# Two graph layers on Trainium2: first x rows loaded, small scalings moved from POOL to DVE, six final norms moved from DVE to POOL, and all engine orders rewritten

## The chip, the cores and the metric

The kernel runs on the 8 cores of one Trainium2 chip. Each core works on one of the 8 batch elements, and no core talks to another. A core has five engines with queues of their own: TensorE (PE, with its weight loads shown as PEld), VectorE (DVE), ScalarE (ACT), GpSimd (POOL) and SyncE (SP, which here only issues DMAs). Each takes its instructions in the order in which they are written, and they meet at semaphores. The metric is the time of one execution in microseconds (us) on the slowest core; smaller is better.

## The reference

```python
def _L0_gnn_ref(x, a, kernel):
    t = jnp.einsum('bnm,bmf->bnf', a, x)
    out = jax.nn.relu(jnp.einsum('bnf,fd->bnd', t, kernel))
    mask = (jnp.sum((x != 0).astype(jnp.float32), axis=-1, keepdims=True) > 0).astype(jnp.float32)
    return out * mask

def _L1_gnn_ref(x, adj, W):
    deg = jnp.sum(adj, axis=-1, keepdims=True)
    agg = jnp.einsum('bij,bjf->bif', adj, x) / jnp.maximum(deg, 1e-6)
    cat = jnp.concatenate([x, agg], axis=2)
    return jax.nn.relu(jnp.einsum('bnf,of->bno', cat, W))

x = _layernorm(x + _L0_gnn_ref(x, adj, L0_gnn_kernel), axis=-1)
x = _layernorm(x + _L1_gnn_ref(x, adj, L1_gnn_W), axis=-1)
```

The shapes are x (8, 1024, 256), adj (8, 1024, 1024), the first layer's kernel (256, 256) and W (256, 512), all float32.

## The kernel before

On a core the 1024 rows are 8 tiles of 128. Layer 0 first forms y = x * kernel (four pairs of tiles, `project_y`, `project_y_heads`, `project_y_rests`, from a transposed copy `xt_in` of x) and then aggregates adj * y tile by tile. Layer 1 projects the normalised rows x1 of a tile with both halves of W at once (`project_uz`: u for the row itself, z for its neighbours) and aggregates adj * z. To keep float32 accuracy with fast matmuls, adj, y, W, x1 and z are split into a high and a low fp16 part: a tile of layer 0 is then 8 matmuls each of `high_y_high`, `high_y_low` and `low_y_high`, and a block (i, k) of `aggregate1` is three matmuls. Tile 0 of layer 0 is done in plain float32 (`aggregate_plain`), so that it needs no split.

Splitting a tile of adj needs a power of two that fits it. ACT takes the absolute values and their row sums (`abs_adj`, L574), PE adds the sums over the partitions with a matrix `down` and then adds a tiny constant `least` in a second matmul (`sum_magnitudes`, L302 and L303), DVE turns the sum into a scale (`set_scale`, L713), POOL forms the high part (`adj_high`, L193) and DVE the low part (`adj_low`, L729). The same holds for W (`abs_w`, `w_high`, `w_low`) and for y, whose scale `y_s` comes from the sums of all four pieces of `xt_in` (`abs_x`, `sum_x`, `end_sum_x`, `scale_of_y`) and from the largest element of the kernel (`top_of_k`, `top_across`, `top_of_tops`, `row_of_top`, `top_everywhere`, `square_of_top`).

`units(i)` and `epsilon(i)` on POOL (L199, L204) form the scale of a whole tile and its epsilon, one column each. ACT scales x by the unit (`x_scaled`, L604), DVE adds it to the aggregate (`add_x`), takes statistics (`sums`, `variance`), ACT takes the root, DVE inverts it (`inverse_root`), POOL normalises (`norm0`, L209, with the mean negated by DVE in `negate_mean`). Then x1 is split (`x1_high` on ACT, `x1_low` on DVE), transposed by a DMA from SP (L166) and projected. For tiles 0 and 1 x is not loaded early: PE transposes it back from `xt_in` (`transpose_x`, L391) into a PSUM bank, whose reuse by tile 2 has to wait for both readers. At the end DVE does `divide`, `residual`, `sums`, `variance`, `inverse_root` and `norm1` of every tile; the last tile is cut into three parts of columns. SP stores tiles 0 to 3, 4 and 5, 6, and 7.

The order on every engine is written out by hand, one long list each. PE begins with 20 warm-up matmuls on zeros (L429). SP loads the kernel, four pieces of `xt_in`, adj tiles 0 to 3, W, adj tile 4, the whole of x, and adj tiles 5 to 7, in this order.

## Time and profile before

| | us |
|---|---|
| median of 3 runs | 76.7 (76.4 to 79.2) |
| the profiled execution's own time | 76.84 |
| its span on the slowest core, core 3 (all cores: 73.1 to 74.1) | 74.1 |
| PE busy | 67.1 |
| DVE busy | 50.9 |
| ACT busy | 34.9 |
| POOL busy | 25.8 |

The span runs from the first to the last instruction of a core; 2.7 us of the execution lie around it. A busy time is the time in which at least one instruction of an engine was under way; since matmuls are pipelined, an instruction's duration is longer than its step to the next one, and a PE that is always busy can still be slowed by small gaps. Steps are read from start to start. Timelines give start, duration (of a merged row: of the group), engine, line, operation, names and count; behind it stands in brackets what ended an idle time.

### The profile page before, as it was taken

The page shows a single profiled execution, that of the slowest core. Times are in us where ns is not written, and L with a number is a line of the kernel's source. Part 1 is how long each engine was busy: PE and PEld are TensorE (multiplying, and loading weights), DVE is VectorE, ACT ScalarE, POOL GpSimd, SP SyncE. Part 2 cuts the span into 40 slices and gives each one's busy share as a digit, 9 for nine tenths or more (in the row PEclk, how much of TensorE's full clock was granted, in tenths as well). Part 3 has the DMA queues.
Part 4 walks back from the last instruction along what each step waited for, and adds up shares of the span by engine and source line. Part 5 has one row for each costly group of instructions (what it writes and reads, how often), then busy time and mean ns, then how long its engine had stood idle before and what let it go on. Part 6 is the DMA issues. An engine that isn't in the chain of part 4 may idle for free.

```text
span 74.1 us, 1610 instructions; the slowest of 8 cores (73.1 to 74.1 us)
## 1 busy us (share of the span) xinstructions
PE 67.1 (91%) x578; PEld 53.7 (73%) x578; DVE 50.9 (69%) x161; ACT 34.9 (47%) x83; POOL 25.8 (35%) x47
## 2 busy tenths in 40 slices
PE   4997599998999999999999999999999999999600
PEld 3784479986888888577877776657578888889500
DVE  0062047898599769999699668762031999997970
ACT  6260572995948897279803554444240023040110
POOL 5000330008999970699999209200000000000000
PEclk9999999999999999999999999999999999999996
DMA  0897999999999863000203033370000000008412
GB/s 7 268 145 207 277 283 312 343 352 303 332 285 347 310 131 73 9 9 16 55 0 71 5 69 73 67 78 5 0 0 0 0 9 0 0 0 274 150 53 93
DMA packets 7096, 9.28 MB, mean 125 GB/s; under 512 B 4656, under 2 KB 4912, under 8 KB 6960
## 3 DMA queue, kind: packets, MB, share of 16 engines
q1 hardware_dynamic: 7088, 9.18, 44.6%
q8 instruction: 4, 0.07, 0.5%
q14 instruction: 4, 0.03, 0.3%
HBM read 7.08 MB, written 1.05 MB: 110 GB/s over the span
## 4 chain that ended last, share of the span: by engine, by line
PE 74%; DMA 9%; DVE 9%; POOL 2%; issue 1%; SPq 1%; ACT 0%; DVEq 0%; POOLq 0%
PE agg_ps L337 9%; DMA xt_in<-xt 9%; PE agg_ps L349 9%; PE agg_ps L343 8%; PE uz_ps L410 5%; PE uz_ps L404 5%; PE uz_ps L403 5%; PE agg_ps L371 4%; PE agg_ps L370 4%; PE agg_ps L372 4%; PE uz_ps L255 3%; DVE y_l L723 3%; PE tr_ps L370 2%; PE sum_ps L371 2%; PE tr_ps L372 2%; PE tr_ps L371 2%
## 5 line engine op out<-in xcount | busy, mean ns | idle before, releaser
L614 ACT ACTIVATE std<-moments,eps 128x1 f32<-128x1 f32 x16 | 4.7, 293 | 20.8 <-DVE moments L756 20.8
L193 POOL TENSOR_SCALAR adj_h<-adj_in,scale 128x1024 f16<-128x1024 f32 x8 | 8.9, 1114 | 9.0 <-DVE scale L713 8.9
L729 DVE SCALAR_TENSOR_TENSOR adj_l<-adj_in,scale,adj_h 128x1024 f16<-128x1024 f32 x8 | 10.2, 1276 | 0.2 <-POOL adj_h L193 0.2
L574 ACT ACTIVATE adj_l<-adj_in 128x1024 bf16<-128x1024 f32 x8 | 8.3, 1041 | 0.0
L349 PE MATMUL agg_ps<-y_h,adj_l 128*128 128x257 f16 x56 | 8.1, 273 | 0.0
L337 PE MATMUL agg_ps<-y_h,adj_h 128*128 128x257 f16 x56 | 7.7, 273 | 0.2 <-POOL adj_h L193 0.2
L209 POOL TENSOR_SCALAR x<-pre,less_mean,rstd 128x256 f32<-128x256 f32 x8 | 6.5, 818 | 3.9 <-DVE rstd L764 2.8
L343 PE MATMUL agg_ps<-y_l,adj_h 128*128 128x256 f16 x56 | 7.7, 272 | 0.0
L782 DVE SCALAR_TENSOR_TENSOR z_l<-uz_ps,z_h 128x256 f16<-128x256 f32 x8 | 3.4, 419 | 5.5 <-ACT z_h L623 5.4
L371 PE MATMUL agg_ps<-z_l,adj_h 128*128 128x256 f16 x24 | 6.5, 273 | 0.0
L372 PE MATMUL agg_ps<-z_h,adj_l 128*128 128x256 f16 x24 | 6.5, 273 | 0.0
L370 PE MATMUL agg_ps<-z_h,adj_h 128*128 128x256 f16 x24 | 6.5, 272 | 0.0
L337 PEld LDWEIGHTS agg_ps<-y_h,adj_h 128*128 128x128 f16 x56 | 5.2, 97 | 1.7 <-POOL adj_h L193 0.6
L751 DVE BATCH_NORM_STATS2 stats<-pre 128x6 f32<-128x256 f32 x15 | 6.2, 419 | 0.1
L404 PE MATMUL uz_ps<-w_h,x1t 128*128 128x512 f16 x16 | 6.1, 379 | 0.0
L403 PE MATMUL uz_ps<-w_h,x1t 128*128 128x512 f16 x16 | 6.1, 379 | 0.0
L343 PEld LDWEIGHTS agg_ps<-y_l,adj_h 128*128 128x128 f16 x56 | 5.3, 97 | 0.9
L349 PEld LDWEIGHTS agg_ps<-y_h,adj_l 128*128 128x128 f16 x56 | 5.3, 98 | 0.7
L623 ACT ACTIVATE z_h<-uz_ps 128x256 f16<-128x256 f32 x8 | 3.0, 381 | 5.7 <-PE uz_ps L410 5.7
L255 PE MATMUL uz_ps<-k_in,xt_in 128*128 128x256 f32 x16 | 4.3, 392 | 1.3 <-DMA xt_in<-xt 1.3
L429 PE MATMUL agg_ps<-warm 128*128 128x256 f16 x20 | 4.0, 391 | 1.1 <-DVE warm L884 1.1
L410 PE MATMUL uz_ps<-w_l,x1t 128*128 128x512 f16 x16 | 4.8, 379 | 0.0
(130 smaller groups left out, 168.2 us busy)
## 6 DMA issues: line engine op xcount, KB each, us to landing
adj_in<-adjt SPq DMA_DIRECT2D x8, 512.0 KB, 12.4
xt_in<-xt SPq DMA_DIRECT2D x4, 256.0 KB, 6.5
x_in<-x SPq DMA_DIRECT2D x1, 1024.0 KB, 15.5
w_in<-w SPq DMA_DIRECT2D x1, 512.0 KB, 11.6
out<-res SPq DMA_DIRECT2D x1, 512.0 KB, 3.4
k_in<-k SPq DMA_DIRECT2D x1, 256.0 KB, 2.8
out<-res SPq DMA_DIRECT2D x1, 256.0 KB, 2.7
out<-res SPq DMA_DIRECT2D x2, 128.0 KB, 1.9
```

The costliest lines, as they stand in the source:

```text
L193: nc.gpsimd.tensor_scalar(adj_h[:, i], adj_in[:, i], col(scale, i), 1.0, ALU.mult, ALU.mult).then_inc(adjh_ready, 1)
L337: nc.tensor.matmul(agg_ps[i % 3][:, 0:F + 1], adj_block(adj_h, i, k), y_h[:, k, 0:F + 1], start=(k == 0), stop=False)
L343: nc.tensor.matmul(agg_ps[i % 3][:, 0:F], adj_block(adj_h, i, k), y_l[:, k], start=False, stop=False)
L349: last = nc.tensor.matmul(agg_ps[i % 3][:, 0:F + 1], adj_block(adj_l, i, k), y_h[:, k, 0:F + 1], start=False, stop=(k == T - 1))
L370: nc.tensor.matmul(bank[:, 0:F], adj_block(adj_h, i, k), z_h[:, k], start=(k == 0), stop=False)
L371: nc.tensor.matmul(bank[:, 0:F], adj_block(adj_h, i, k), z_l[:, k], start=False, stop=False)
L372: last = nc.tensor.matmul(bank[:, 0:F], adj_block(adj_l, i, k), z_h[:, k], start=False, stop=(k == T - 1))
L403: nc.tensor.matmul(uz_ps[i % 2][:], x1t[:, i, 0, k], w_h[:, k], start=(k == 0), stop=False)
L404: nc.tensor.matmul(uz_ps[i % 2][:], x1t[:, i, 1, k], w_h[:, k], start=False, stop=False)
L410: last = nc.tensor.matmul(uz_ps[i % 2][:], x1t[:, i, 0, k], w_l[:, k], start=False, stop=(k == FT - 1))
L574: nc.scalar.activation(adj_l[:, i].bitcast(bf16), adj_in[:, i], ACT.Abs, accum_out=col(mag, i)).then_inc(mag_ready[i], 1)
L729: nc.vector.scalar_tensor_tensor(adj_l[:, i], adj_in[:, i], col(scale, i), adj_h[:, i], ALU.mult, ALU.subtract).then_inc(adjl_ready, 1)
```

## The change

- x of tiles 0 and 1 is loaded by a DMA of its own ahead of W (`x_first`), the rest of x where x was loaded. `transpose_x` goes, with its waits; `add_x_first` and `x_scaled(1)` read the loaded x.
- The tiny constant of `sum_magnitudes` is put by POOL into one extra column of `adj_in` and `w_in` (both padded by 16), which `abs_adj` and `abs_w` sum with the rest, so that a column takes one matmul and not two.
- `units` and `epsilon` are on DVE instead of POOL, and `norm0` subtracts the mean itself, so that `negate_mean` goes.
- `norm1` of tiles 0 to 5 is on POOL (`first_out`), of tiles 6 and 7 on DVE as before. v shares its buffer with pre0.
- 17 warm-ups instead of 20.
- The orders of PE, ACT, DVE and POOL are new lists. On PE `top_across` and `top_everywhere` come before pair 1 of y; tile 0's plain aggregation comes in two runs, and tile 1's three groups are no longer mixed with tile 2's; tile 7 of layer 0 begins before tile 6 has ended. On DVE `set_scale(6)`, `set_scale(7)` and `adj_low(0)` stand earlier, and the second layer's tail is rewritten.

```diff
-    WARM_UPS = 20
+
+    PAD = 16
+    WARM_UPS = 17
...
-        adj_in = sb("adj_in", [P, T, N])
-        adj_h, adj_l = sb("adj_h", [P, T, N], fp16), sb("adj_l", [P, T, N], fp16)
+        adj_in = sb("adj_in", [P, T, N + PAD])
+        adj_h, adj_l = sb("adj_h", [P, T, N], fp16), sb("adj_l", [P, T, N + PAD], fp16)
...
-        u, v, pre1, res = sb("u", [P, T, F]), sb("v", [P, T, F]), sb("pre1", [P, T, F]), sb("res", [P, T, F])
+        u, v, pre1, res = sb("u", [P, T, F]), pre0, sb("pre1", [P, T, F]), sb("res", [P, T, F])
...
             for i in range(4):
                 load_adj(i)
-            sp.dma_start(w_in[:], w1).then_inc(w_loaded, 16)
+            sp.dma_start(x_in[:, 0:PER], x[:, 0:PER]).then_inc(x_first, 16)
+            sp.dma_start(w_all, w1).then_inc(w_loaded, 16)
             load_adj(4)
-            sp.dma_start(x_in[:], x).then_inc(x_loaded, 16)
+            sp.dma_start(x_in[:, PER:T], x[:, PER:T]).then_inc(x_loaded, 16)
             for i in range(5, T):
                 load_adj(i)
...
             for first, end in STORES:
-                sp.wait_ge(out_ready, end)
+
+                sp.wait_ge(first_out if end <= POOL_NORMS else out_ready, end if end <= POOL_NORMS else end - POOL_NORMS)
                 sp.dma_start(out[:, first:end], res[:, first:end]).then_inc(stored, 16)
...
-            nc.gpsimd.memset(least[:], LEAST / P).then_inc(consts, 1)
+            nc.gpsimd.memset(adj_in[:, :, N:N + 1], LEAST / P).then_inc(least_ready, 1)
+            nc.gpsimd.memset(w_in[:, FT * 2 * F:FT * 2 * F + 1], LEAST / P).then_inc(least_ready, 1)
...
-            nc.gpsimd.memset(col(eps0, 0), LN_EPS / X1_UP ** 2).then_inc(eps0_ready, 1)
+            nc.gpsimd.memset(col(eps0, 0), LN_EPS / X1_UP ** 2).then_inc(eps0_first, 1)
...
                 pool.wait_ge(scale_ready[i], 1)
-                nc.gpsimd.tensor_scalar(adj_h[:, i], adj_in[:, i], col(scale, i), 1.0, ALU.mult, ALU.mult).then_inc(adjh_ready, 1)
-
-            def units(i):
-
-                pool.wait_ge(ys_ready, 1)
-                pool.wait_ge(scale_ready[i], 1)
-                nc.gpsimd.tensor_scalar(col(up, i), col(scale, i), y_s[:], 1.0, ALU.mult, ALU.mult).then_inc(up_ready, 1)
-
-            def epsilon(i):
-
-                pool.wait_ge(up_ready, i)
-                nc.gpsimd.tensor_scalar(col(eps0, i), col(up, i), col(up, i), LN_EPS / X1_UP ** 2, ALU.mult, ALU.mult).then_inc(eps0_ready, 1)
+                nc.gpsimd.tensor_scalar(adj_h[:, i], adj_in[:, i, 0:N], col(scale, i), 1.0, ALU.mult, ALU.mult).then_inc(adjh_ready, 1)
 
             def norm0(i):
                 pool.wait_ge(rstd_ready[0], i + 1)
-                pool.wait_ge(less_ready, i + 1)
-                nc.gpsimd.tensor_scalar(x1[:, i], pre0[:, i], col(less_mean, i), rstd[:, 0, i:i + 1], ALU.add, ALU.mult).then_inc(x1_ready, 1)
+                nc.gpsimd.tensor_scalar(x1[:, i], pre0[:, i], moments[:, 0, i, 0:1], rstd[:, 0, i:i + 1], ALU.subtract, ALU.mult).then_inc(x1_ready, 1)
+
+            def norm1(i):
+                pool.wait_ge(rstd_ready[1], i + 1)
+                nc.gpsimd.tensor_scalar(res[:, i], pre1[:, i], moments[:, 1, i, 0:1], rstd[:, 1, i:i + 1], ALU.subtract, ALU.mult).then_inc(first_out, 1)
 
...
             xt_round(0)
             xt_round(1)
             adj_high(1)
-            units(1)
-            epsilon(1)
             adj_high(2)
-            units(2)
-            units(3)
             adj_high(3)
             norm0(0)
-            epsilon(2)
-            epsilon(3)
+            adj_high(4)
+            adj_high(5)
+            adj_high(6)
             norm0(1)
-            adj_high(4)
-            units(4)
-            adj_high(5)
+            adj_high(7)
             norm0(2)
-            adj_high(6)
-            units(5)
-            epsilon(4)
             norm0(3)
-            epsilon(5)
-            units(6)
-            units(7)
-            adj_high(7)
-            epsilon(6)
             norm0(4)
-            epsilon(7)
+            adj_high(0)
             norm0(5)
             norm0(6)
-            adj_high(0)
             norm0(7)
+            norm1(0)
+            norm1(1)
+            norm1(2)
+            norm1(3)
+            norm1(4)
+            norm1(5)
 
...
-                nc.tensor.matmul(col(sum_ps, c), down[:], col(mag, c), start=True, stop=False)
-                nc.tensor.matmul(col(sum_ps, c), down[:], least[:], start=False, stop=True).then_inc(sum_done[c], 1)
+                nc.tensor.matmul(col(sum_ps, c), down[:], col(mag, c), start=True, stop=True).then_inc(sum_done[c], 1)
...
-            def transpose_x(i):
-
-                pe.wait_ge(xt_loaded[i // PER], 16)
-                pe.wait_ge(ident_ready, 1)
-                for k in range(FT):
-                    last = nc.tensor.transpose(x_ps[:, i, k * P:(k + 1) * P], xt_in[:, i // PER, k, i % PER * P:(i % PER + 1) * P], ident[:])
-                last.then_inc(xtr_done, 1)
-
...
+            top_across()
             project_y(0, 0)
-            top_across()
             project_y(0, 1)
+            top_everywhere()
             project_y(1, 0)
-            transpose_x(0)
-            top_everywhere()
             project_y(1, 1)
+            project_y_heads(2, 0)
             sum_x(0)
             sum_x(1)
-            project_y_heads(2, 0)
-            transpose_x(1)
             sum_x(2)
-            project_y_rests(2, 0)
             sum_x(3)
             end_sum_x()
+            project_y_heads(3, 0)
+            project_y_rests(2, 0)
             project_y_heads(2, 1)
-            project_y_rests(2, 1)
-            project_y_heads(3, 0)
             project_y_rests(3, 0)
             project_y_heads(3, 1)
+            project_y_rests(2, 1)
             project_y_rests(3, 1)
             sum_rows(0)
-            aggregate_plain(0, 4)
-            sum_magnitudes(1)
             sum_rows(1)
             sum_rows(2)
             sum_rows(3)
             sum_rows(4)
+            aggregate_plain(0, 2)
             sum_rows(5)
+            sum_magnitudes(1)
             sum_rows(6)
             sum_rows(7)
-            aggregate_plain(4, 6)
-            high_y_high(1, 0, 4)
+            aggregate_plain(2, 8)
+            high_y_high(1, 0, 2)
             sum_magnitudes(2)
-            aggregate_plain(6, 8)
-            high_y_high(1, 4, 8)
+            high_y_high(1, 2, 8)
+            high_y_low(1, 0, 8)
             sum_magnitudes(3)
-            high_y_low(1, 0, 8)
-            low_y_high(1, 0, 2)
-            high_y_high(2, 0, 4)
-            low_y_high(1, 2, 8)
-            high_y_high(2, 4, 8)
-            high_y_low(2, 0, 4)
+            low_y_high(1, 0, 8)
+            high_y_high(2, 0, 8)
+            high_y_low(2, 0, 8)
             sum_magnitudes(T)
-            high_y_high(3, 0, 8)
-            high_y_low(2, 4, 8)
-            high_y_low(3, 0, 4)
+            high_y_high(3, 0, 4)
             low_y_high(2, 0, 4)
             sum_magnitudes(4)
...
+                act.wait_ge(least_ready, 2)
                 with nc.allow_low_precision("a bound from above that only sets a power of two"):
-                    nc.scalar.activation(adj_l[:, i].bitcast(bf16), adj_in[:, i], ACT.Abs, accum_out=col(mag, i)).then_inc(mag_ready[i], 1)
+                    nc.scalar.activation(adj_l[:, i, 0:N + 1].bitcast(bf16), adj_in[:, i, 0:N + 1], ACT.Abs, accum_out=col(mag, i)).then_inc(mag_ready[i], 1)
...
             abs_x(0)
             abs_x(1)
-            keep_y(0)
             abs_x(2)
             abs_x(3)
+            keep_y(0)
             y_high(0)
+            abs_adj(1)
             y_high(1)
             y_high(2)
-            abs_adj(1)
             y_high(3)
             abs_adj(2)
+            relu_first()
+            abs_adj(3)
             x_scaled(1)
-            abs_adj(3)
-            relu_first()
+            root(0, 0)
             abs_w()
-            root(0, 0)
             abs_adj(4)
...
-            def negate_mean(i):
-                dve.wait_ge(moments_ready[0], i + 1)
-                nc.vector.tensor_scalar(col(less_mean, i), moments[:, 0, i, 0:1], -1.0, None, ALU.mult).then_inc(less_ready, 1)
+            def units(i):
+
+                dve.wait_ge(ys_ready, 1)
+                dve.wait_ge(scale_ready[i], 1)
+                nc.vector.tensor_scalar(col(up, i), col(scale, i), y_s[:], None, ALU.mult).then_inc(up_ready, 1)
+
+            def epsilon(i):
+
+                dve.wait_ge(up_ready, i)
+                nc.vector.tensor_scalar(col(eps0, i), col(up, i), col(up, i), LN_EPS / X1_UP ** 2, ALU.mult, ALU.mult).then_inc(eps0_ready, 1)
 
...
+            invert_w()
+            add_x(2)
             adj_low(4)
             w_low()
             set_scale(5)
-            add_x(2)
+            sums(0, 1)
+            units(4)
+            epsilon(2)
+            set_scale(6)
...
             residual(1)
             sums(1, 0)
+            divide(2)
             sums(1, 1)
-            divide(2)
             variance(1, 0)
             residual(2)
+            divide(3)
+            sums(1, 2)
+            divide(4)
+            residual(3)
             inverse_root(1, 0)
-            sums(1, 2)
             variance(1, 1)
-            divide(3)
+            residual(4)
             variance(1, 2)
-            residual(3)
+            sums(1, 3)
+            divide(5)
+            residual(5)
             inverse_root(1, 1)
-            sums(1, 3)
-            norm1(0)
-            norm1(1)
+            sums(1, 4)
+            sums(1, 5)
+            variance(1, 3)
+            divide(6)
             inverse_root(1, 2)
-            divide(4)
-            residual(4)
-            norm1(2)
-            sums(1, 4)
-            divide(5)
-            variance(1, 3)
-            residual(5)
+            residual(6)
+            inverse_root(1, 3)
+            sums(1, 6)
             variance(1, 4)
-            inverse_root(1, 3)
-            sums(1, 5)
-            norm1(3)
+            variance(1, 5)
+            variance(1, 6)
+            divide_part(0)
+            residual_part(0)
             inverse_root(1, 4)
-            variance(1, 5)
-            norm1(4)
+            divide_part(1)
+            sums_part(0)
             inverse_root(1, 5)
-            divide(6)
-            norm1(5)
-            residual(6)
-            divide_part(0)
-            sums(1, 6)
-            residual_part(0)
-            divide_part(1)
-            variance(1, 6)
-            sums_part(0)
             divide_part(2)
             residual_part(1)
             residual_part(2)
```

The new list of DVE between its shown parts goes on in the same way; per instruction it is that of before with `units(1)` to `units(7)`, `epsilon(1)` to `epsilon(7)` put in and `negate_mean` taken out. In `aggregate1` of PE the blocks of tiles 0 to 5 are the same 48 in another order, with (6, 0 to 7) and the three parts of tile 7 last, as before.

## Rows read from the trace of the kernel before

**Rows 1.** The page, core 3: engine busy times, and the chain that ended last by engine.
```profile
PE 67.1 (91%) x578; PEld 53.7 (73%) x578; DVE 50.9 (69%) x161; ACT 34.9 (47%) x83; POOL 25.8 (35%) x47
...
PE 74%; DMA 9%; DVE 9%; POOL 2%; issue 1%; SPq 1%; ACT 0%; DVEq 0%; POOLq 0%
```

**Rows 2.** Waits of PE, core 3: for whom, us in total, times, longest.
```profile
PE uz_ps L255 <- DMA xt_in<-xt: 1.3, 1, 1.3
...
PE agg_ps L337 <- POOL adj_h L193: 0.2, 1, 0.2
```

**Rows 3.** Timeline of PE, core 3, from the second piece of x on.
```profile
8.21 1.13 PE L255 MATMUL uz_ps<-k_in,xt_in 128*128 128x256 f32 x4 [1.30 <-DMA xt_in<-xt]
9.18 0.38 PE L391 MATMUL agg_ps<-ident,xt_in 128*128 128x128 f32 x2
9.49 0.48 PE L422 MATMUL agg_ps<-k_row,ones_row 1*128 1x128 f32 x2
9.90 1.13 PE L255 MATMUL uz_ps<-k_in,xt_in 128*128 128x256 f32 x4
```

**Rows 4.** Busy by stretch, core 3: length, PE, PEld, DVE, ACT, POOL, granted clock, DMA.
```profile
57.10:66.90 9.80, 9.80 (x93) 8.79 (x92) 9.52 (x35) 2.13 (x7) 0.00 (x0) 1.00 0.01 2
66.90:69.70 2.80, 2.74 (x72) 2.62 (x69) 2.48 (x9) 0.15 (x1) 0.00 (x0) 1.00 0.86 281
```

**Rows 5.** Timeline of DVE, core 3, the second layer's tail.
```profile
57.22 0.48 DVE L820 SCALAR_TENSOR_TENSOR v<-sum_ps,rdeg,u 128x256 f32<-128x256 f32 x1 [1.56 <-PE sum_ps L372]
...
58.01 0.75 DVE L825 SCALAR_TENSOR_TENSOR pre<-v,x 128x256 f32<-128x256 f32 x2
58.68 0.74 DVE L751 BATCH_NORM_STATS2 stats<-pre 128x6 f32<-128x256 f32 x2
59.34 0.47 DVE L820 SCALAR_TENSOR_TENSOR v<-tr_ps,rdeg,u 128x256 f32<-128x256 f32 x1
59.73 0.17 DVE L756 BATCH_NORM_AGGREGATE moments<-stats 128x2 f32<-128x6 f32 x1
59.84 0.42 DVE L825 SCALAR_TENSOR_TENSOR pre<-v,x 128x256 f32<-128x256 f32 x1
...
71.40 0.41 DVE L768 TENSOR_SCALAR res<-pre,moments,rstd 128x256 f32<-128x256 f32 x1
```

**Rows 6.** Stores of the page: KB each, us from issue to landing.
```profile
out<-res SPq DMA_DIRECT2D x1, 512.0 KB, 3.4
...
out<-res SPq DMA_DIRECT2D x2, 128.0 KB, 1.9
```

**Rows 7.** Timeline of PE, core 3, one pair of magnitude sums and two groups.
```profile
18.41 0.17 PE L302 MATMUL sum_ps<-mag,down 128*128 128x1 bf16 x1
18.44 0.16 PE L303 MATMUL sum_ps<-least,down 128*128 128x1 bf16 x1
...
27.19 1.05 PE L337 MATMUL agg_ps<-y_h,adj_h 128*128 128x257 f16 x8
28.08 1.03 PE L343 MATMUL agg_ps<-y_l,adj_h 128*128 128x256 f16 x8
```

**Rows 8.** Timeline of PE, the warm-ups of core 3.
```profile
1.06 4.02 PE L429 MATMUL agg_ps<-warm 128*128 128x256 f16 x20 [1.06 <-DVE warm L884]
```

**Rows 9.** Timeline of DVE, core 3, low parts of adj and W.
```profile
27.18 1.28 DVE L729 SCALAR_TENSOR_TENSOR adj_l<-adj_in,scale,adj_h 128x1024 f16<-128x1024 f32 x1
28.39 1.27 DVE L734 SCALAR_TENSOR_TENSOR w_l<-w_in,scale,w_h 128x1024 f16<-128x1024 f32 x1
...
38.68 1.27 DVE L729 SCALAR_TENSOR_TENSOR adj_l<-adj_in,scale,adj_h 128x1024 f16<-128x1024 f32 x1
```

**Rows 10.** Timeline of POOL, core 3, two first norms.
```profile
38.79 1.59 POOL L209 TENSOR_SCALAR x<-pre,less_mean,rstd 128x256 f32<-128x256 f32 x1
...
44.42 0.55 POOL L209 TENSOR_SCALAR x<-pre,less_mean,rstd 128x256 f32<-128x256 f32 x1 [2.21 <-DVE rstd L764]
```

**Rows 11.** Timeline of PE on core 1, its first projection.
```profile
5.30 1.60 PE L255 MATMUL uz_ps<-k_in,xt_in 128*128 128x256 f32 x4
```

339 lines of the change are left out of this document (171 added, 168 removed).

## The prediction, made before the result was known

> **What bounds the kernel now.** I read the page first: PE is busy for 67.1 of 74.1 us on core 3, and the chain that ended last is PE for 74% of its length, DMA 9%, DVE 9% [rows 1]. So the kernel is a string of matmuls with a head that waits for data and a tail that follows the last matmul. The waits of PE come next: behind the warm-ups it waits twice only, 1.3 us for the second piece of x and 0.2 us for the first high part of adj [rows 2]. From 8.21 us, when that piece lands, PE is never idle for long, and its last matmul ends in the stretch from 66.90 to 69.70 us, of which it fills 2.74 us, so at 69.64 [rows 3, 4]. DVE then finishes: its last norm starts at 71.40 and takes 0.41 us, to 71.81, which is 2.2 us behind PE [rows 5]. The last store takes 1.9 us from issue to landing [rows 6], and this makes the 74.1. Hence a saving counts if PE does not do the work after 8.21 us, or if PE does it while it waits before 8.21; work of DVE, ACT or POOL counts only where its result comes later than PE wants it, or behind 69.64.
>
> **What leaves PE's path.** (a) Two pairs of transposes. The first stands at 9.18 and the next instruction starts at 9.49, 0.31 us; by columns it is less: four projections of 256 columns in float32 take from 8.21 to 9.18, 0.24 us each, so two of 128 columns take 0.24 us [rows 3]. Two pairs are 0.5 to 0.6 us. (b) `top_everywhere` stands at 9.49 and what follows at 9.90, 0.41 us [rows 3]; the new order puts it ahead of pair 1, where PE had 1.3 us of idle time [rows 2]. That needs its row of the kernel's top early: `top_across` now comes before the first projection, so it is there. (c) Nine second matmuls of the magnitude sums: 18.41 to 18.44, 0.03 us each [rows 7], 0.27 us. The extra column costs ACT one element in 1025, nothing. (d) The wait of 0.2 us for the first high part [rows 2]: the scale of y comes earlier because ACT sums all four pieces before it copies pair 0, ACT does adj 1 before pairs 1 to 3, and PE now does all of tile 0's plain aggregation before it wants that high part, so I take the whole 0.2 as gained. Together 0.55 + 0.41 + 0.27 + 0.2 = 1.4 us.
>
> **The warm-ups.** Twenty of them take from 1.06 to 5.08 us [rows 8]; three fewer end some 0.6 us sooner. On core 3 this is worth nothing, as the piece of x that lands at 8.21 is behind them. On a core where that piece lands early the three may be worth their time, while (b) is worth nothing there, since PE has no idle time to put it in; the two differ by 0.2 us, so cores of both kinds gain about the same.
>
> **What is added or moved, at no cost.** The x of two tiles is one more DMA ahead of W and adj 4. It brings 256 KB forward, as much as half of W, which moves both later by some 1.0 us (stores of 512 and 128 KB land 1.5 us apart, 384 KB for 1.5 us [rows 6]; an estimate for loads). The rest of x lands when it did. ACT reaches W behind two tiles of magnitudes, so W's new landing is still ahead of it. DVE gets seven units and seven epsilons and loses eight negated means; a one-column operation steps by 0.1 us (59.73 to 59.84) [rows 5], so this is 0.6 us more spread over 30 us. POOL loses 14 small operations and is rarely wanted before it is ready.
>
> **New waits.** This is where I expect to lose something, since the middle lists are cut close. Steps of 8 matmuls take 0.89 us (27.19 to 28.08) [rows 7], and a low part of adj or of W 1.2 us of DVE (27.18 to 28.39) [rows 9]. Between the end of tile 2 and `sum_magnitudes(6)`, which needs `set_scale(5)`, PE has four such groups, 3.56 us. DVE does in that time a degree, a unit, an inverse (0.1 each), `add_x` (0.4, as a divide), two low parts (2.4) and a scale (0.15), 3.25 us and a hand-over of some 0.2: a margin of 0.1. The same count gives no margin at `sum_magnitudes(3)` (ACT: relu of tile 0, then adj 3, against 16 matmuls of PE), at the low part of tile 5, and at z of tile 2, whose DVE list stands behind `adj_low(0)`, which waits for POOL. Each can cost between nothing and 0.3 us. I take 0.1 at each of the four, 0.4 us; the bounds are 0 and 1.2. Where PE is held up there, all later work moves with it.
>
> **The tail.** In the new order tile 0 of layer 1 is complete 21 blocks of three matmuls before the last tile's parts begin: 63 steps of 0.11 are 7.0 us, and part 0 ends half of the last 2.8 us later, so 8.4 us after tile 0. Until then DVE has 7 divides at 0.39 (59.34 to 59.73), 7 residuals at 0.34 (58.01 to 58.68 for two), 7 sums at 0.33, 7 variances at 0.11 and 4 inverse roots at 0.1 [rows 5]: 2.7 + 2.4 + 2.3 + 0.8 + 0.4 = 8.6 us. DVE is 0.2 us late at part 0 and has until part 2, 1.4 us later, with 1.0 us of work: it is level again. With the six norms still on it, 6 x 0.33 = 2 us more, it would not be. So the tail stays at 2.2 us behind PE: no gain, no loss (bounds: 0.2 gained, 0.4 lost).
>
> On POOL a norm takes 0.55 us alone and 1.59 us beside a low part of adj on DVE, which takes 1.27 [rows 9, 10]. In the tail no DVE instruction is longer than 0.5 us. Norms 2 to 5 follow `divide(6)`: tile 6 is complete 2.8 us ahead of PE's end, 69.64 - 1.0 - 2.8 = 65.8, and with a hand-over of 0.2 and the divide of 0.4 they begin at 66.4. Norm 5 has its root two short instructions behind part 1's divide, at about 68.8, and is done at 69.4. The store of 4 and 5 goes out ahead of the last norm on DVE (71.8 - 1.0 = 70.8), and that of tiles 0 to 3, 3.4 us from issue to landing [rows 6], goes out near 67.8 and lands at 71.2. So the last store of 1.9 us still sets the end.
>
> **The sum.** 1.4 - 0.4 = 1.0 us less: 76.84 - 1.0 = 75.8 us for the profiled execution. It lies 0.14 us above the median of 76.7, so the forecast is 75.7.
>
> **Rivals.** *The waits eat the gain* (27%). DVE has 50.9 us of work [rows 1] in an order where PE often needs the last result, and if the four places cost 0.25 each, 1.0 in all, the time is 76.3. For it: the margins above; against it: PE waited nowhere in the middle before. *No new wait* (19%): the full 1.4 us, and DVE 0.1 to 0.2 sooner at the end, gives 75.1. *Slower: the norms on POOL* (4%). If each of norms 2 to 5 took 1.59 us as beside a low part [rows 10], they would end at 66.4 + 6.4 = 72.8, and the store of 4 and 5 and the two behind it in SP's order would end 2.0 us later than forecast plus two issues of 0.35: 78.4. It decides from 1.1 us a norm on (66.4 + 4 x 1.1 = 70.8). Against it: the slow norm lay beside one long DVE instruction, and here they are short. The Trainium skill, GPSIMD Engine Reference, section Specifications, says that GpSimd shares its SBUF interfaces with VectorE and contends with instructions that have two SBUF inputs; a residual is one, and held up by one of them each (0.42 us) a norm would take 1.0 us. By that the sum is still the same. *Slower: the clock* (2%). On core 1 the first four projections took 1.60 us at 5.30 [rows 11], against 1.13 us at 8.21 on core 3 [rows 3]: some cores reach the upper level (2.4 GHz) later, though the granted clock reads 1.00 in [rows 4]. If with fewer warm-ups y were done at 1.2 GHz, up to 4 us would be added. The forecast has what is left, 48%.
>
> **Range and chances.** 2% of 76.7 is 1.5 us, about what this kernel's runs can tell from no change. The forecast's own range is 75.3 to 76.2. To hold 8 in 10 it takes in most of *the waits* and *no new wait*: 75.0 to 76.7. Faster by over 2% means under 75.2: *no new wait*, 0.19, and 0.01 of the forecast's edge, 0.20. Slower by over 2% is the last two rivals, 0.06. The rest is 0.74.
>
> **What would show it.** In the changed kernel's trace: no L391-like transposes and one matmul for each magnitude sum; pair 3 of y done about 1 us earlier counted from the landing of piece 1; PE's waits, which list the four places if they cost; PE's last matmul near 68.6 on a core like core 3; the last norm on DVE 2.2 us behind it; POOL's second norms at 0.55 to 1.0 us; the last store still the one of 128 KB after DVE. The prediction is wrong if PE's waits add up to over 1 us, if DVE enters the parts more than 0.5 us late, or if POOL's last norm comes behind DVE's.

## The result, and the profile after

The changed kernel takes 81.45 us (median of 4 runs, 81.4 to 82.35) where the kernel before takes 76.55 (median of 4, 75.66 to 79.2): 1.071 times as long, with a 95% interval of 1.058 to 1.084. It is slower by 4.9 us. The profiled execution took 81.5 us, and its slowest core, now core 6, has a span of 79.7 us (all cores: 78.0 to 79.7) against 74.1. Some executions of any version fall in a slower state, which the medians count and the ratios leave out, and of "transposes back" below, whose profiled execution was such a one, only cores 1 to 6 are read.

The page of the changed kernel, core 6: busy time by engine, the chain that ended last, and three groups of POOL (busy us, mean ns of one). POOL is in the chain for 18%, where it was 2% [rows 1].

```profile
PE 67.4 (85%) x562; PEld 53.1 (67%) x562; DVE 49.5 (62%) x161; ACT 35.7 (45%) x83; POOL 30.6 (38%) x40
...
DVE 21%; DMA 20%; POOL 18%; PE 13%; SPq 8%; ACT 5%; issue 5%; POOLq 2%; DVEq 0%; ACTq 0%
...
L202 POOL TENSOR_SCALAR adj_h<-adj_in,scale 128x1024 f16<-128x1024 f32 x8 | 9.7, 1219 | 13.9 <-DVE scale L691 13.9
L206 POOL TENSOR_SCALAR x<-pre,moments,rstd 128x256 f32<-128x256 f32 x8 | 10.7, 1340 | 7.6 <-DVE rstd L749 7.6
L210 POOL TENSOR_SCALAR res<-pre,moments,rstd 128x256 f32<-128x256 f32 x6 | 7.6, 1280 | 15.0 <-DVE rstd L749 15.0
```

A norm of 256 columns (L206, L210) takes as long as the high part of 1024 columns of adj (L202). Before it took 0.55 us when nothing was beside it [rows 10].

Timeline of the changed kernel, core 6: three first norms, the last matmul of PE, the last norm of DVE, the second norms of POOL and the stores.

```profile
31.94 1.21 POOL L206 TENSOR_SCALAR x<-pre,moments,rstd 128x256 f32<-128x256 f32 x1
...
49.58 2.42 POOL L206 TENSOR_SCALAR x<-pre,moments,rstd 128x256 f32<-128x256 f32 x2 [1.77 <-DVE rstd L749]
...
66.69 1.38 POOL L210 TENSOR_SCALAR res<-pre,moments,rstd 128x256 f32<-128x256 f32 x1 [14.69 <-DVE rstd L749]
68.40 6.25 POOL L210 TENSOR_SCALAR res<-pre,moments,rstd 128x256 f32<-128x256 f32 x5 [0.32 <-DVE rstd L749]
...
71.36 0.19 PE L372 MATMUL agg_ps<-z_h,adj_l 128*128 128x64 f16 x1
...
73.44 0.67 DVE L753 TENSOR_SCALAR res<-pre,moments,rstd 128x256 f32<-128x256 f32 x1
...
72.26 3.72 SPq L179 DMA_DIRECT2D out<-res  x4
```

Its last stores (KB each, us from issue to landing), which took 1.9 before [rows 6]:

```profile
out<-res SPq DMA_DIRECT2D x2, 128.0 KB, 3.8
```

And of the kernel before, core 3, two rows that the tail is measured against: PE's last matmul and the four stores.

```profile
69.44 0.19 PE L383 MATMUL agg_ps<-z_h,adj_l 128*128 128x64 f16 x1
...
66.16 6.01 SPq L171 DMA_DIRECT2D out<-res  x4
```

These rows close the account of the 5.6 us between the spans. PE's last matmul starts at 71.36 instead of 69.44: 1.9 us. DVE's last norm starts 2.08 us behind it instead of 1.96, and takes 0.67 instead of 0.41 [rows 5]: 0.4 (it runs beside a norm of POOL; on core 0 it takes 0.41, and there POOL's last five take 6.39 us instead of 6.25). DVE is then done at 74.11, but POOL only at 68.40 + 6.25 = 74.65, and SP's list puts the store of tiles 4 and 5 ahead of the two last: the last store leaves at 72.26 + 3.72 = 75.98, 1.87 us behind DVE, where it left at 72.17, 0.36 us behind DVE (71.81): 1.5. It lands 3.7 us later instead of 1.9: 1.8. The sum is 5.6.

What holds PE up: its waits on core 6, which were the two of [rows 2]. L359 is the first matmul of a block of the second layer, L295 a magnitude sum. By their places in PE's list the sums are those of W (at 22.34 us) and adj 4 (24.41), the blocks those that need z of tile 2 (46.32) and of tile 4 (53.30).

```profile
PE agg_ps L359 <- DVE z_l L767: 0.9, 1, 0.9
PE sum_ps L295 <- ACT adj_l L550: 0.9, 1, 0.9
PE tr_ps L359 <- DVE z_l L767: 0.6, 1, 0.6
PE sum_ps L295 <- ACT w_l L556: 0.6, 1, 0.6
```

The waits for z stand on all eight cores (1.5 to 1.9 us in all). Those for the magnitudes differ: 1.0 to 1.5 us on cores 1, 3, 5 and 6, at most 0.4 on 0, 2, 4 and 7. The loads of the two kinds of core differ too. Stretch of 14 to 18 us: length, busy PE, PEld, DVE, ACT, POOL, granted clock, DMA share, GB/s; first core 6, then core 7.

```profile
14.00:18.00 4.00, 4.00 (x31) 3.34 (x30) 3.85 (x10) 3.23 (x7) 1.11 (x1) 1.00 0.92 143
```

```profile
14.00:18.00 4.00, 4.00 (x31) 3.33 (x30) 3.84 (x9) 3.01 (x7) 1.11 (x1) 1.00 1.02 384
```

In this stretch cores 1, 3, 5 and 6 got 126 to 143 GB/s and the others 349 to 384, one of each pair (0,1), (2,3), (4,5), (6,7). Before, all eight had 316 to 351. The DMA engines count as busy for 92% of the time at 143 GB/s, so it is not that nothing was asked of them.

So three things were open: why a norm on POOL costs 1.21 us, why one core of each pair loads slowly, and why the last store takes twice as long.

### The profile page after: what moved, and what is told of

It reads as the page before. It is cut to its first block, busy times and chain, and to the rows that moved or that the text cites. A ratio compares the mean times of both kernels' runs of the same rounds, so it can differ in the third digit from the quotient of the medians.

```text
span 79.7 us, 1570 instructions; the slowest of 8 cores (78.0 to 79.7 us)
## 1 busy us (share of the span) xinstructions
PE 67.4 (85%) x562; PEld 53.1 (67%) x562; DVE 49.5 (62%) x161; ACT 35.7 (45%) x83; POOL 30.6 (38%) x40
## 4 chain that ended last, share of the span: by engine, by line
DVE 21%; DMA 20%; POOL 18%; PE 13%; SPq 8%; ACT 5%; issue 5%; POOLq 2%; DVEq 0%; ACTq 0%
DMA adj_in<-adjt 20%; POOL x L206 8%; POOL res L210 6%; POOL adj_h L202 4%; DVE adj_l L707 4%; SPq L157 3%; DVE pre L803 3%; DVE pre L808 3%; DVE x_parts L763 2%; SPq L154 2%; ACT x_parts L597 2%; DVE stats L729 2%; PE uz_ps L385 2%; PE uz_ps L391 2%; PE uz_ps L384 2%
## 5 line engine op out<-in xcount | busy, mean ns | idle before, releaser
L202 POOL TENSOR_SCALAR adj_h<-adj_in,scale 128x1024 f16<-128x1024 f32 x8 | 9.7, 1219 | 13.9 <-DVE scale L691 13.9
L206 POOL TENSOR_SCALAR x<-pre,moments,rstd 128x256 f32<-128x256 f32 x8 | 10.7, 1340 | 7.6 <-DVE rstd L749 7.6
L210 POOL TENSOR_SCALAR res<-pre,moments,rstd 128x256 f32<-128x256 f32 x6 | 7.6, 1280 | 15.0 <-DVE rstd L749 15.0
L550 ACT ACTIVATE adj_l<-adj_in 128x1025 bf16<-128x1025 f32 x8 | 8.4, 1054 | 1.6 <-DMA adj_in<-adjt 1.6
L338 PE MATMUL agg_ps<-y_h,adj_l 128*128 128x257 f16 x56 | 7.6, 273 | 0.0
L359 PE MATMUL agg_ps<-z_h,adj_h 128*128 128x256 f16 x24 | 6.5, 273 | 0.9 <-DVE z_l L767 0.9
L597 ACT ACTIVATE x_parts<-x 128x256 f16<-128x256 f32 x8 | 3.3, 410 | 6.3 <-POOL x L206 6.3
L763 DVE TENSOR_TENSOR x_parts<-x,x_parts 128x256 f16<-128x256 f32 x8 | 3.4, 423 | 4.4 <-ACT x_parts L597 4.4
```

What stands on the lines that cost most here:

```text
L202: nc.gpsimd.tensor_scalar(adj_h[:, i], adj_in[:, i, 0:N], col(scale, i), 1.0, ALU.mult, ALU.mult).then_inc(adjh_ready, 1)
L206: nc.gpsimd.tensor_scalar(x1[:, i], pre0[:, i], moments[:, 0, i, 0:1], rstd[:, 0, i:i + 1], ALU.subtract, ALU.mult).then_inc(x1_ready, 1)
L210: nc.gpsimd.tensor_scalar(res[:, i], pre1[:, i], moments[:, 1, i, 0:1], rstd[:, 1, i:i + 1], ALU.subtract, ALU.mult).then_inc(first_out, 1)
L338: last = nc.tensor.matmul(agg_ps[i % 3][:, 0:F + 1], adj_block(adj_l, i, k), y_h[:, k, 0:F + 1], start=False, stop=(k == T - 1))
L359: nc.tensor.matmul(bank[:, 0:F], adj_block(adj_h, i, k), z_h[:, k], start=(k == 0), stop=False)
L550: nc.scalar.activation(adj_l[:, i, 0:N + 1].bitcast(bf16), adj_in[:, i, 0:N + 1], ACT.Abs, accum_out=col(mag, i)).then_inc(mag_ready[i], 1)
```

## Experiments

### Four forms of the norm: is it the operator or the operand?

The change altered two things in `norm0`: the operator (add a negated mean, now subtract the mean) and the operand (a column of `less_mean`, now a column of `moments`).

```diff
-                nc.gpsimd.tensor_scalar(x1[:, i], pre0[:, i], col(less_mean, i), rstd[:, 0, i:i + 1], ALU.add, ALU.mult).then_inc(x1_ready, 1)
+                mean = moments[:, 0, i, 0:1] if i in (2, 3, 6, 7) else col(less_mean, i)
+                op = ALU.subtract if i in (1, 3, 5, 7) else ALU.add
+                nc.gpsimd.tensor_scalar(x1[:, i], pre0[:, i], mean, rstd[:, 0, i:i + 1], op, ALU.mult).then_inc(x1_ready, 1)
```

> The kernel before, with four forms of norm0 on POOL by tile: tiles 0 and 4 add the negated mean (as before), 1 and 5 subtract the negated mean, 2 and 6 add the mean itself, 3 and 7 subtract the mean itself (as the changed kernel does). Tiles 1, 2, 5 and 6 so compute x plus mean and not x minus mean. Theory A, the operator is slow on POOL: the odd tiles take 1.21 us, the even ones 0.55 where no long DVE instruction lies beside them. Theory B, the operand is slow (a column of the moments array, whose neighbour DVE has just written, and not a column of its own): tiles 2, 3, 6, 7 take 1.21 us. Theory C, both are innocent and the 1.21 us come from what runs beside them in the changed kernel: no form differs from 0.55.

Timelines of POOL and, for two low parts of adj, of DVE, core 1: the norms of tiles 0 to 7 in order. Odd tiles subtract; tiles 2, 3, 6 and 7 read `moments`.

```profile
22.47 0.55 POOL L211 TENSOR_SCALAR x<-pre,less_mean,rstd 128x256 f32<-128x256 f32 x1
...
24.72 1.22 POOL L211 TENSOR_SCALAR x<-pre,less_mean,rstd 128x256 f32<-128x256 f32 x1
...
31.58 0.55 POOL L211 TENSOR_SCALAR x<-pre,moments,rstd 128x256 f32<-128x256 f32 x1 [0.60 <-DVE rstd L766]
...
33.75 1.27 DVE L731 SCALAR_TENSOR_TENSOR adj_l<-adj_in,scale,adj_h 128x1024 f16<-128x1024 f32 x1
33.94 2.17 POOL L211 TENSOR_SCALAR x<-pre,moments,rstd 128x256 f32<-128x256 f32 x1
...
38.91 1.28 DVE L731 SCALAR_TENSOR_TENSOR adj_l<-adj_in,scale,adj_h 128x1024 f16<-128x1024 f32 x1
39.10 1.51 POOL L211 TENSOR_SCALAR x<-pre,less_mean,rstd 128x256 f32<-128x256 f32 x1
...
41.87 1.21 POOL L211 TENSOR_SCALAR x<-pre,less_mean,rstd 128x256 f32<-128x256 f32 x1 [1.02 <-DVE less_mean L762]
...
44.62 0.55 POOL L211 TENSOR_SCALAR x<-pre,moments,rstd 128x256 f32<-128x256 f32 x1 [1.54 <-DVE rstd L766]
...
46.24 1.39 POOL L211 TENSOR_SCALAR x<-pre,moments,rstd 128x256 f32<-128x256 f32 x1
```

With nothing long beside it, an add takes 0.55 with either operand. A subtract of `less_mean` takes 1.21 or 1.22; the one of `moments` took 1.39 here, and 1.21 in the changed kernel. It is the operator alone. Beside a low part of adj on DVE, the add of tile 4 takes 1.51 and the subtract of tile 3 2.17: the hold-up of 0.96 comes on top of either (both norms start 0.19 us behind the low part). The Trainium skill, GPSIMD Engine Reference, section Specifications, says that GpSimd's SBUF interfaces are shared with VectorE, with contention when a VectorE instruction has two SBUF inputs. The trace agrees: it explains the 1.59 of [rows 10], and not the 1.21.

### The norms with add: both, the first alone, the second alone

The changed kernel with a column of DVE that negates the mean (14 of them, one column each), and with add on POOL, in both norms or in one (the edit of the first norm is shown):

```diff
-                nc.gpsimd.tensor_scalar(x1[:, i], pre0[:, i], moments[:, 0, i, 0:1], rstd[:, 0, i:i + 1], ALU.subtract, ALU.mult).then_inc(x1_ready, 1)
+                pool.wait_ge(less_ready, i + 1)
+                nc.gpsimd.tensor_scalar(x1[:, i], pre0[:, i], col(less_mean, i), rstd[:, 0, i:i + 1], ALU.add, ALU.mult).then_inc(x1_ready, 1)
```

> The changed kernel with norm0 and norm1 on POOL adding a mean that DVE negates (14 one-column operations of 0.1 us more on DVE), else the same orders. Theory A (price of the subtracting form): 14 norms of 0.55 in place of 1.22 us; the last matmul comes 1 to 2 us sooner, since x1 of a tile is 0.67 us earlier in the chain that PE waits for, and the POOL chain of norms 2 to 5 behind divide(6) shrinks by 2.7 us: 76 to 77 us in all, PE's waits for z under 0.5 us. Theory D (the orders themselves are bad, the norms only fill slack): 80 to 81 us.

> The changed kernel with only norm0 adding a negated mean. Theory A: the middle is repaired and the tail not. PE's last matmul 1 to 2 us sooner, all of it kept at the end, since the tail hangs on divide(6), which moves too: 79.5 to 80.5 us. If norm0's 0.67 us were hidden it would stay at 81.5.

> The changed kernel with only norm1 on POOL adding a negated mean. Theory A: the tail is repaired and the middle not: the last store is again the one behind DVE's last norm, and the end lies some 4.5 us behind PE's last matmul in place of 8: 78 to 79 us. If the four stores in a row were the cause of the late end and not the norms: no change from 81.5.

| add in | time, us | to the kernel before (95%) |
|---|---|---|
| neither (the change) | 81.45 | 1.071 (1.058 to 1.084) |
| first norms | 79.45 | 1.041 (1.036 to 1.045) |
| second norms | 79.79 | 1.047 (1.042 to 1.051) |
| both | 78.22 | 1.022 (1.013 to 1.030) |

The operator costs 1.071 - 1.022 = 0.049 of 76.4, 3.7 us, give or take about 1 us by the intervals. Taken away in the first norms alone it gives back 0.030, 2.3 us, and in the second alone 0.025, 1.9 us; together these are the whole as far as the intervals can tell. The time with add in both is longer than the 76 to 77 us expected, and so is that with add in the second norms (78 to 79 expected). The first ones work through z: with add in them, alone or in both, no core waits for z any more, and on the cores that load fast PE's last matmul starts at 68.10 (mean of four) instead of 69.98. The second ones work through the order of SP: with add in them alone, the last store again leaves 0.36 us behind DVE (on core 7 at 74.36, DVE being done at 74.00), instead of 1.87. POOL's tail with add in both, core 1:

```profile
67.95 1.19 POOL L213 TENSOR_SCALAR res<-pre,less_mean,rstd 128x256 f32<-128x256 f32 x2 [0.68 <-DVE rstd L760]
69.68 1.20 POOL L213 TENSOR_SCALAR res<-pre,less_mean,rstd 128x256 f32<-128x256 f32 x2 [0.54 <-DVE rstd L760]
...
71.62 0.41 DVE L764 TENSOR_SCALAR res<-pre,moments,rstd 128x256 f32<-128x256 f32 x1
```

POOL now waits for its inputs (0.5 to 0.7 us) and is done at 70.9, 0.7 us ahead of DVE's last norm. But the kernel is still 2% slower than before, and the slow cores are still there: 1, 3, 4 and 7 in this profile, with 132 to 164 GB/s in the stretch of 14 to 18 us and 353 to 379 on the others. Their last matmul starts at 69.55 (mean) against 68.10.

### The slow cores: place of the load, or its gaps?

What is new there is the load of x of two tiles ahead of W. It takes 2 KB out of every 8 KB row of x in memory. Either its place or these gaps could matter. Four kernels tell them apart. With both norms by add, and the first x from a tensor of its own without gaps:

```diff
-            sp.dma_start(x_in[:, 0:PER], x[:, 0:PER]).then_inc(x_first, 16)
+            sp.dma_start(x_in[:, 0:PER], x01).then_inc(x_first, 16)
...
```

> The kernel with both norms adding (add_both), and the first DMA of x read from a tensor of its own, in which the 2 KB of every partition follow one another without a gap, and not 2 KB out of every 8 KB. In add_both one core of each pair (0,1), (2,3), (4,5), (6,7) moves only 80 to 140 GB/s from 15 to 17 us, the other 360 to 400. Theory G (the gaps: the strided reads of all cores fall on few channels of the shared memory): no core falls under 250 GB/s there, PE's waits for magnitudes go, the cores end within 1 us of each other, 76.3 to 76.7 us in all. Theory S (size: 128 packets of 2 KB are slow in any layout): one core of each pair still falls to about 100 GB/s, 78 us.

With both norms by add, x in one load at its old place, and PE's transposes back (in the stretch where PE waits for the second piece):

```diff
-            sp.dma_start(x_in[:, 0:PER], x[:, 0:PER]).then_inc(x_first, 16)
...
-            sp.dma_start(x_in[:, PER:T], x[:, PER:T]).then_inc(x_loaded, 16)
+            sp.dma_start(x_in[:], x).then_inc(x_loaded, 16)
...
+            transpose_x(0)
+            transpose_x(1)
             project_y(1, 0)
...
```

> add_both with x of tiles 0 and 1 transposed by PE again, both ahead of pair 1, and x loaded in one DMA of 8 KB a partition, where it was before. No early load of x is left. Theory X (the early load costs the slow cores 1.5 to 2 us): no dip from 14 to 18 us, 0.4 us more work on PE but in its idle time ahead of pair 1; 76.3 to 76.8 us. If the dips come from something else in the new kernel (the padded rows of adj): one core of each pair is still slow, 78 us.

The kernel before, with x in the two loads of the change, but both at the old place:

```diff
-            sp.dma_start(x_in[:], x).then_inc(x_loaded, 16)
+            sp.dma_start(x_in[:, 0:PER], x[:, 0:PER]).then_inc(x_loaded, 16)
+            sp.dma_start(x_in[:, PER:T], x[:, PER:T]).then_inc(x_loaded, 16)
...
-                    act.wait_ge(x_loaded, 16)
+                    act.wait_ge(x_loaded, 32)
```

> The kernel before with x in two DMAs, tiles 0 and 1 (2 KB out of every 8 KB) and then the rest, both where x was loaded, behind adj 4. Nothing waits for the first alone. Theory G: somewhere from 18 to 24 us one core of each pair falls to about 100 GB/s for 2 to 3 us. Theory P (only the place ahead of W matters): no dip.

And the kernel before with the first of these ahead of W, as in the change:

```diff
+            sp.dma_start(x_in[:, 0:PER], x[:, 0:PER]).then_inc(x_loaded, 16)
             sp.dma_start(w_in[:], w1).then_inc(w_loaded, 16)
             load_adj(4)
-            sp.dma_start(x_in[:], x).then_inc(x_loaded, 16)
+            sp.dma_start(x_in[:, PER:T], x[:, PER:T]).then_inc(x_loaded, 16)
...
-                    act.wait_ge(x_loaded, 16)
+                    act.wait_ge(x_loaded, 32)
```

> The kernel before with x of tiles 0 and 1 loaded ahead of W and the rest in its old place; its transposes stay and nothing waits for the early load alone. Theory X: W and the adj tiles behind it land 1 to 3 us later on one core of each pair, which waits for them; 77.3 to 78.5 us. If the early load is harmless and add_both loses elsewhere: 76.2 to 76.7 us, no dip.

"Cores that dip" are those that fall to 91 to 145 GB/s in the stretch named.

| kernel | time, us | to the kernel before (95%) | cores that dip |
|---|---|---|---|
| no gaps | 76.5 | 1.001 (0.997 to 1.005) | none |
| transposes back | 77.18 | 1.011 (1.007 to 1.016) | none |
| before, two loads at the old place | 76.4 (one run) | not measured | 1, 2, 5, 6, at 18 to 20 us |
| before, first x ahead of W | 76.62 | 1.008 (1.003 to 1.013) | 0, 2, 4, 6, at 14 to 18 us |

The same view of the stretches as above. Without gaps, core 6, 14 to 18 us:

```profile
14.00:18.00 4.00, 4.00 (x30) 3.41 (x27) 3.94 (x11) 3.59 (x7) 1.17 (x2) 1.00 1.03 314
```

The kernel before with the two loads at the old place, core 5, 18 to 20 us:

```profile
18.00:20.00 2.00, 2.00 (x18) 1.67 (x17) 1.19 (x5) 2.00 (x4) 1.97 (x4) 1.00 0.68 91
```

The kernel before with x first, core 2, 14 to 18 us, and what PE waits for there:

```profile
14.00:18.00 4.00, 3.79 (x35) 2.97 (x35) 3.63 (x8) 3.14 (x8) 1.72 (x3) 1.00 0.83 140
```

```profile
PE sum_ps L303 <- ACT w_l L580: 0.9, 1, 0.9
```

It is the gaps. The dip goes with them and follows them to a later place, where it costs nothing that one run can tell: W is ahead of it there and lands 11.3 to 12.3 us after its issue (11.6 to 13.4 before). That the gap-free load also reads another tensor is not the reason, since the kernel before reads the same tensor x in one load and no core dips. Nor is every gap harmful: the rest of x, 6 KB out of every 8, has gaps of 2 KB in the kernel without gaps in the first load too, and there no core falls under 263 GB/s from 14 to 24 us. Ahead of W the load makes W late: 14.3 to 15.9 us from issue to landing on the dipping cores, 12.1 to 13.8 on the others. In the kernel before that costs 0.8%, less than the 77.3 us or more expected: of the four dipping cores only core 2 waits for the magnitudes of W. With both norms by add the gap-free load is worth 1.022 - 1.001, 1.6 us. What the trace can't show is why one core of each pair dips and the other doesn't. The Trainium skill, HBM Reference, section Specifications, says that the two cores of a domain share its bandwidth, about 358 GB/s each when both load. The kernel before agrees with that (316 to 351 on each core of a pair); the dip doesn't follow from it, since pair (6,7) together drew only 143 + 384 GB/s.

With the transposes back, PE's last matmul starts at 68.36 (mean of cores 1 to 6), 0.6 later than without gaps (67.77 on the same cores). That is the 0.5 to 0.6 us that the prediction gave the transposes, and not hidden in PE's wait ahead of pair 1, as the 76.3 to 76.8 us expected had it.

### The stores: the gain arrives at PE and DVE, and not at the end

Without gaps PE's last matmul starts at 67.65 (mean of the cores) against 68.84 before, and on the slowest core at 68.56 against 69.44. The time is still that of before. Timeline of the kernel without gaps, core 3, and its stores:

```profile
68.56 0.19 PE L375 MATMUL agg_ps<-z_h,adj_l 128*128 128x64 f16 x1
...
70.63 0.41 DVE L764 TENSOR_SCALAR res<-pre,moments,rstd 128x256 f32<-128x256 f32 x1
...
68.17 3.23 SPq L180 DMA_DIRECT2D out<-res  x4
```

```profile
out<-res SPq DMA_DIRECT2D x2, 128.0 KB, 3.1
```

The last store leaves at 68.17 + 3.23 = 71.40, 0.8 us sooner than before, but takes 3.0 us instead of 1.9 (the last two take 2.6 to 3.5 over the cores, where before it was 1.9 to 2.1). All four stores, 1 MB, leave a core within 3.2 us, where before it was 6.0, because the new list of DVE puts the variances and inverse roots of tiles 0 to 5 late. What that does is seen in the stretch of 70 to 71 us of core 3 (columns as above), first of the kernel before, then of the one without gaps:

```profile
70.00:71.00 1.00, 0.00 (x0) 0.00 (x0) 1.00 (x8) 0.13 (x1) 0.00 (x0) 1.00 0.00 0
```

```profile
70.00:71.00 1.00, 0.00 (x0) 0.00 (x0) 0.86 (x4) 0.30 (x1) 0.00 (x0) 1.00 0.54 209
```

Before, the large stores are out of the way by then and nothing moves, so the last two have the memory to themselves; without gaps the large store lands only at 68.17 + 2.8 = 71.0, with the 256 KB behind it, so both are still under way when the last two are about to leave. Three kernels test whether this bunching is the cost. First, without gaps and with DVE's tail in an order that finishes each tile at once:

```diff
-            sums(1, 0)
-            divide(2)
-            sums(1, 1)
-            variance(1, 0)
-            residual(2)
...
+            sums(1, 0)
+            variance(1, 0)
+            residual(1)
+            sums(1, 1)
+            negate_mean1(0)
+            inverse_root(1, 0)
+            variance(1, 1)
+            divide(2)
...
```

> The kernel of contig (both norms adding, first load of x without gaps) with another order of DVE between divide(0) and divide_part(2): each tile's variance and inverse root directly behind its sums, so that POOL's norms and the stores of tiles 0 to 5 go out some 2 to 3.5 us sooner. In contig the last matmul and the last norm of DVE come 0.8 to 1.9 us sooner than in the kernel before, but the last store takes 2.6 to 3.5 us from issue to landing against 1.9 to 2.1. Theory T (the stores stand too close together): the last store is back at about 2.0 us, PE and DVE end as in contig, 75.1 to 75.5 us, ratio 0.985 to 0.99. If the time at the end has another cause (the whole DMA side slower in the new kernel): last store still 3 us, ratio 1.00.

Then, without gaps and the store of four tiles as two of two:

```diff
-    STORES = [(0, T // 2), (T // 2, T - 2),
+    STORES = [(0, 2), (2, T // 2), (T // 2, T - 2),
```

> The kernel of contig with the store of tiles 0 to 3 cut into two (0 and 1, 2 and 3), DVE's order unchanged. The first goes out when norm 1 is done, 1.3 us ahead of the store that it is cut from. Theory T: half of the first 512 KB is gone by then, the last store lands 0.4 to 0.8 us sooner: ratio 0.99 to 0.995. One more issue on SP (0.35 us) is hidden.

And the kernel before, where only the first store is held back until the statistics of tile 6:

```diff
+                if first == 0:
+                    sp.wait_ge(stats_ready[1], T - 1)
                 sp.wait_ge(out_ready, end)
```

> The kernel before with the store of tiles 0 to 3 held back until the statistics of tile 6 are taken, some 2.4 us ahead of DVE's end and 2.8 us later than it went out, all else equal. Theory T: PE and DVE end as before, the last store takes 3 us and not 1.9, 77.2 to 77.5 us, ratio 1.010 to 1.016. If stores in a row cost nothing: ratio 1.00.

| kernel | time, us | to the kernel before (95%) | last stores, us |
|---|---|---|---|
| early order | 77.43 | 1.017 (1.008 to 1.025) | 1.9 to 2.0 |
| five stores | 77.1 | 1.013 (1.003 to 1.022) | 2.4 to 3.5 |
| before, first store held | 77.69 | 1.024 (1.014 to 1.034) | 2.4 to 3.8 |

The last is the clean test, since nothing but the start of one store differs. Core 3, stores in time and by size:

```profile
68.63 3.11 SPq L173 DMA_DIRECT2D out<-res  x4
```

```profile
out<-res SPq DMA_DIRECT2D x1, 256.0 KB, 5.3
out<-res SPq DMA_DIRECT2D x2, 128.0 KB, 3.6
```

PE ends as in the kernel before (69.00 on this core), DVE's last norm starts at 70.96, and the kernel is 1.8 us slower (1.1 to 2.6 by the interval; 1.010 to 1.016 was expected). So bunching costs 1 us and more. Whether the delay arises in the core's own queue or in the memory that the cores share is not shown. Five stores don't bring the 0.99 to 0.995 expected: the first leaves sooner (65.39 on core 4), but what lies just ahead of the last two, the store of tiles 4 and 5, still leaves with them.

The early order mends the stores, as expected, and loses more on DVE, so that its time misses the 0.985 to 0.99 expected. Timeline of DVE, core 3, one tile of that order:

```profile
66.42 0.48 DVE L814 SCALAR_TENSOR_TENSOR pre<-agg_ps,rdeg,u 128x256 f32<-128x256 f32 x1
66.93 0.43 DVE L819 SCALAR_TENSOR_TENSOR pre<-pre,x 128x256 f32<-128x256 f32 x1
...
67.41 0.41 DVE L732 BATCH_NORM_STATS2 stats<-pre 128x6 f32<-128x256 f32 x1
67.85 0.18 DVE L737 BATCH_NORM_AGGREGATE moments<-stats 128x2 f32<-128x6 f32 x1
67.95 0.48 DVE L814 SCALAR_TENSOR_TENSOR pre<-sum_ps,rdeg,u 128x256 f32<-128x256 f32 x1
...
72.11 0.41 DVE L764 TENSOR_SCALAR res<-pre,moments,rstd 128x256 f32<-128x256 f32 x1
```

A residual right behind its divide starts 0.51 us after it; with another instruction between, a divide steps by 0.39 [rows 5]. A variance right behind its sums starts 0.44 after them, against 0.33 for sums. Some 0.1 us are lost at each pair of which the second needs the first, and the last norm starts 3.8 us behind PE (68.32 to 72.11) instead of 2.07.

### Two tiles woven together

So the last kernel has no gaps, and norms that come early, with the steps of two tiles between each other so that few instructions need the one ahead of them:

```diff
+            divide(0)
+            divide(1)
+            residual(0)
+            residual(1)
+            sums(1, 0)
+            sums(1, 1)
+            variance(1, 0)
+            divide(2)
+            variance(1, 1)
+            negate_mean1(0)
+            inverse_root(1, 0)
+            residual(2)
...
```

> The kernel with the first x in a tensor of its own and GpSimd adding the negated mean, with VectorE's tail put in another order: the variance and the inverse root of a tile come soon after its sums, but the steps of two tiles are woven together so that only few instructions need the one right before them. Theory (what eats the gain is the bunching of the stores, and what the other early order lost was the 0.1 us of each dependent pair): VectorE's last norm starts about 2.1 to 2.6 us behind TensorE's last matmul, against 2.07 with the late order and 3.8 with the first early order; the 512 KB store goes out by 67 us and the last 128 KB stores land in 1.9 to 2.1 us instead of 3.1; the time is 0.985 to 0.99 of the kernel before, 75.2 to 75.6 us. Rival (the ends of PE vary from core to core and profile to profile by more than the stores cost, and the slowest core decides): the ratio stays at 0.995 to 1.01 although the stores are short. Rival (VectorE's tail is full, any early norm delays a later step whatever stands between): the last norm comes 3 us or more behind TensorE and the ratio is above 1.01.

It takes 75.97 us (median of 12), against 76.31 for the kernel before: a ratio of 0.991, interval 0.987 to 0.995. Timeline of core 4, its slowest, and its stores:

```profile
68.67 0.19 PE L375 MATMUL agg_ps<-z_h,adj_l 128*128 128x64 f16 x1
...
71.01 0.41 DVE L764 TENSOR_SCALAR res<-pre,moments,rstd 128x256 f32<-128x256 f32 x1
...
66.64 5.14 SPq L180 DMA_DIRECT2D out<-res  x4
```

```profile
out<-res SPq DMA_DIRECT2D x2, 128.0 KB, 2.0
```

The stores spread over 5.1 us, and the last takes 2.0 again. DVE's last norm starts 2.34 us behind PE, 0.3 more than with the late order, and PE's last matmul starts at 67.67 (mean), as without gaps. Both rivals written down for this run are out. The ratio itself fell just short of the 0.985 to 0.99 expected, which went with 2.1 to 2.6 us behind PE. This is the only version that beats the kernel before, by 0.9%.

The chain of kernels, as ratios to the kernel before, is 1.071 (the change), 1.022 (add on POOL), 1.001 (no gaps), 0.991 (stores spread), and the forecast was 75.7 of 76.7, 0.987.

## Why the prediction was wrong

*What leaves PE's path: right.* Tile 0's first matmul of the aggregation starts at 12.88 us (mean of the cores) instead of 13.73, and at 12.75 in the kernel without gaps. That is 0.85 to 1.0 us where 0.55 + 0.41 stood. With the nine magnitude matmuls and the high part's wait, PE's end without gaps is 1.2 us sooner in the mean, 0.9 on the slowest core, against 1.0 forecast. Without gaps PE's waits in the middle are 0 to 0.8 us a core, for the transposed x1 or a magnitude. The clock is out as well: in the changed kernel the eight projections of pair 1 take 1.99 us on all eight cores, the step of 0.24 us of [rows 3], though there are three warm-ups less, and the granted clock reads 1.00 from 6 to 68 us (cores 0, 3, 6 and 7).

*"What is added or moved, at no cost": wrong in the load of x.* The working counted bytes, and asked how much later W comes by volume (1.0 us). The load also had a new shape, 2 KB of every 8, which no load of the kernel before had, and it was priced as if it ran at their rate. Measured, with both norms by add: 1.6 us of the time, by slow loads on one core of each pair, which the magnitudes of W and adj 4 then wait for. The small operations moved to DVE and the extra column cost nothing that shows.

*The price of a norm on POOL: wrong, and the largest miss.* "On POOL a norm takes 0.55 us alone" was read from [rows 10], whose instruction adds a negated mean; the diff has subtract, in a form that no row of before shows. It wanted a range and got a single figure. It takes 1.21. In the first norms it cost 2.3 us. The text had no step for them: the diff's change of `norm0` was named as a `negate_mean` that goes, and its gain and loss were taken as none. In the second norms it cost 1.9 us. There the mechanism was in the rivals, with the point from which it decides, 1.1 us a norm, and 4% of the chance; the five norms took 1.25 each, and POOL came in at 74.65, behind DVE's 74.11, as that rival had it. The cause that it gave, being held by DVE, was not the cause: with add the same norms take 0.61 us in the mean in the same tail, so the residuals of DVE beside them (0.42 us, two SBUF inputs) cost a norm some 0.06 us and not the 0.42 that the prediction reckoned for that case.

*The tail of DVE: right.* DVE's last norm starts 2.08 us behind PE's last matmul (1.96 before), so the new order without six norms keeps it level.

*"The last store of 1.9 us still sets the end": wrong.* The working placed the large store near 67.8 and saw that it lands in time, but held the duration of the last store fixed. With all four stores inside 3.2 us it takes 3.0 to 3.1 us on core 3. In the kernel without gaps this 1.1 us is the whole of the missing gain. In the changed kernel the store takes 3.7.

*The waits: wrong in place and size.* On core 6 PE waits 3.0 us in all, against 0.4 with a bound of 1.2. Of the four places named only one shows there, z of tile 2, with 0.6; z of tile 4 (0.9) and the magnitudes of W (0.6) and adj 4 (0.9) were not among them. These 3.0 us, less the 1.2 that PE's path gives back, are about the 1.9 by which PE's last matmul is late. They are not the tight margins that were reckoned: z is late by the operator, and with add no core waits for it; the magnitudes are late by the gaps, and without them 0.7 us are left on core 3 and 0.3 on core 7. The sign that was to show the prediction wrong, over 1 us of waits of PE, was there on every core, and so was POOL behind DVE.
